# First cross-attention: value and output weights multiplied per head, context rows weighed by the probabilities

## What was changed

Wv and Wo are multiplied per head (`va0`, in the slots of `vt0`, on the transposed x0_v) into `vo_w`; `v0` and its evictions go. After the softmax, `weigh0` multiplies context rows with the transposed probabilities of two head pairs (64 stationary rows, two row halves), ACT copies the result to `OTx`, and `project0` multiplies it with `vo_w` into `Yp`. A copy of the context (`ctxk`) is loaded. Key sums on DVE, key norms on POOL, the conversion of the feed-forward weights, two small products of gains, and the order of the steps are moved around it.

```diff
-    turned0, valued0 = (lambda p: [("vt0", p)] if p < NP else []), (lambda p: [("v0", p, j) for j in both])
-    early = [("k0", i) for i in range(8)] + turned0(0) + turned0(1)
-    for p in range(NP - 1):
-        early += valued0(p) + turned0(p + 2)
-    early += [("kt0", 0), ("kt0", 1)] + valued0(NP - 1)
+    early = [("k0", i) for i in range(8)] + [("va0", i) for i in range(8)] + [("kt0", 0), ("kt0", 1)]
     turned1, valued1 = (lambda g: [("vt1", g)]), (lambda g: [("v1", p, j) for p in (2 * g, 2 * g + 1) for j in both])
     late = [("kt0", i) for i in range(2, 8)] + [("q0", i) for i in range(NP)]
-    late += turned1(0) + turned1(1) + valued1(0) + turned1(2) + valued1(1)
+    weighed = lambda u: [("w0", u, l) for l in both]
+    late += weighed(0) + turned1(0) + weighed(1) + weighed(2) + weighed(3) + turned1(1) + valued1(0) + turned1(2) + valued1(1)
     rope = [(name, u) for u in range(NU) for name in ("qr", "qp", "qn")]
     behind = [("v1", 4, 0), ("va", 0), ("v1", 4, 1), ("v1", 5, 0), ("vt1", 3), ("v1", 5, 1)] + valued1(3)
     rest = [("k1", i) for i in range(4)] + [("q1", i) for i in range(NP)]
...
@@ -374,16 +377,17 @@
                 wait_copied(g, "k0", i)
                 g.tensor_tensor(ksq[:, i, :], raw, raw, ALU.mult).then_inc(k_sq, 1)
 
-            g.wait_ge(d_f0, 16)
-            for c in range(N_F0):
-                cut = slice(768 * c, 768 * c + 768)
-                g.tensor_copy(W0[:, cut], raw0.bitcast(I8)[:, cut]).then_inc(f0_cvt, 1)
             g.wait_ge(k_rs, 1)
             for i in range(8):
                 t, q = i % 2, i // 2
                 raw = kraw[:, t, 4 * q:4 * q + 4, :]
                 g.tensor_tensor(raw, raw, krs0[:, t, 4 * q:4 * q + 4].unsqueeze(2).broadcast_to([P, 4, HD]),
                                 ALU.mult).then_inc(k_norm, 1)
+            g.wait_ge(d_f0, 16)
+            g.wait_ge(ln_done, NT)
+            for c in range(N_F0):
+                cut = slice(768 * c, 768 * c + 768)
+                g.tensor_copy(W0[:, cut], raw0.bitcast(I8)[:, cut]).then_inc(f0_cvt, 1)
 
...
@@ -467,18 +471,17 @@
                                   skip_group_check=True)
                 last.then_inc(step_mm, 1)
 
-            def turned0(p):
-                if p == 0:
+            def values0(i):
+
+                at = step("va0", i)
+                if i == 0:
                     pe.wait_ge(d_xv, 16)
-                if p < NP:
-                    values_turned("vt0", p, xv_w)
-
-            def values0(p):
-                if p % 4 == 0:
-                    pe.wait_ge(d_xo[p // 4], 16)
-                for half in range(2):
-                    values_out("v0", p, half, xo_w, p, False)
-                turned0(p + 2)
+                if i % 4 == 0:
+                    pe.wait_ge(d_xo[i // 4], 16)
+                for l in range(2):
+                    last = mm(ps[:, at, l * D:(l + 1) * D], xv_w[:, 2 * i + l, :], xo_w[:, 2 * i + l, :], start=True, stop=True,
+                              skip_group_check=True)
+                last.then_inc(step_mm, 1)
 
...
+            def weigh0(u):
+
+                pe.wait_ge(U1.pt_ready, u + 1)
+                at = [step("w0", u, l) for l in range(2)]
+                if u == 0:
+                    pe.wait_ge(d_ctxk, 16)
+                for t in range(NT):
+                    for j in range(2):
+                        for l in range(2):
+                            rows = slice(64 * l, 64 * l + 64)
+                            o = ps[:, at[l], :].rearrange("p (q t j m) -> p q t j m", q=2, t=NT, j=2)[:, :, t, j, :]
+                            last = mm(o, ctxk[rows, 2 * t + j, :], PTx[rows, u % 2, :, t, j * T:(j + 1) * T], start=True, stop=True,
+                                      skip_group_check=True)
+                            if (t, j) == (1, 1):
+                                last.then_inc(step_mm, 1)
+
+            def project0(u):
+
+                for l in range(2):
+                    wait_copied(pe, "w0", u, l)
+                if u == 0:
+                    pe.wait_ge(y_read, 2)
+                for l in range(2):
+                    for q in range(2):
+                        for t in range(NT):
+                            last = mm(Yp[:, t, :], OTx[:, u % 2, l, q, t * P:(t + 1) * P], vo_w[:, 4 * u + 2 * q + l, :],
+                                      start=u == 0 and l == 0 and q == 0 and t == 0, stop=u == NU - 1 and l == 1 and q == 1,
+                                      skip_group_check=True)
+                last.then_inc(y_done if u == NU - 1 else U1.o_done, 1)
+
...
-            turned0(0)
-            turned0(1)
-            pe.wait_ge(a0_vbd, 1)
-            for u in range(4):
-                t, hf = divmod(u, 2)
+            values0(0)
+            values0(1)
+
+            def turn0(u):
+
                 pe.wait_ge(U0.p_ready, u + 1)
...
-                values0(2 * u)
-                if u + 2 < 4:
-                    score0(u + 2)
...
-                if u < 3:
-                    values0(2 * u + 1)
-                else:
-                    for i in range(2):
-                        cross_keysT0(i)
+
+            def project0_self(u):
+                t, hf = divmod(u, 2)
...
+            pe.wait_ge(a0_vbd, 1)
+            turn0(0)
+            values0(2)
+            weigh0_self(0)
+            score0(2)
+            turn0(1)
+            project0_self(0)
+            values0(3)
+            weigh0_self(1)
+            score0(3)
+            values0(4)
+            turn0(2)
+            project0_self(1)
+            values0(5)
+            weigh0_self(2)
+            values0(6)
+            turn0(3)
+            project0_self(2)
+            values0(7)
+            weigh0_self(3)
+            for i in range(2):
+                cross_keysT0(i)
+            project0_self(3)
...
-            weigh_pairs(U1, 1, 0)
+            weigh0(0)
+            pe.wait_ge(r_rq, 2)
             turned1(0)
+            weigh0(1)
+            turn_pairs(U1, 2)
+            project0(0)
+            weigh0(2)
+            turn_pairs(U1, 3)
+            project0(1)
+            weigh0(3)
+            project0(2)
+            project0(3)
             turned1(1)
-            for u in range(2, NU):
-                turn_pairs(U1, u)
-                weigh_pairs(U1, 1, u - 1)
-            weigh_pairs(U1, 1, NU - 1)
...
+            turned0(0)
+            values0_copy(0)
+            values0_copy(1)
+            values0_copy(2)
+            turned0(1)
+            exp0(2)
+            values0_copy(3)
+            act.wait_ge(k_red, 8)
+            act_(kss[:], kss[:], ACT.Ln, scale=1.0 / HD, bias=eps5).then_inc(k_ln, 1)
+            act.wait_ge(k_ln, 1)
+            act_(krs0[:], kss[:], ACT.Exp, scale=-0.5).then_inc(k_rs, 1)
+            act.wait_ge(d_const, N_CONST)
+            act_(gqk_c, gq_c, ACT.Copy, scale=gk_c).then_inc(gains, 1)
+            act_(qkw_c, qw_c, ACT.Copy, scale=kw_c).then_inc(gains, 1)
+            values0_copy(4)
+            turned0(2)
+            exp0(3)
+            values0_copy(5)
+            values0_copy(6)
+            turned0(3)
+            values0_copy(7)
+
             def turned_keys(i):
                 n, b, _ = STEP_AT["kt0", i]
                 act.wait_ge(step_mm, n + 1)
                 act_(kT0[:, 2 * i:2 * i + 2, :].rearrange("p h n -> p (h n)"), bank(b), ACT.Copy, scale=gqk_c).then_inc(step_free[b], 1)
...
+            def weighed(u):
+                if u >= 2:
+                    act.wait_ge(U1.o_done, u - 1)
+                for l in range(2):
+                    step_copy(OTx[:, u % 2, l].rearrange("p q n -> p (q n)"), ("w0", u, l))
+
+            weighed(0)
             exp_pairs(U1, 2)
             exp_pairs(U1, 3)
             turned1(0)
+            weighed(1)
+            turned_pairs(U1, 2)
+            weighed(2)
+            turned_pairs(U1, 3)
+            weighed(3)
             turned1(1)
-            for u in (2, 3):
-                turned_pairs(U1, u)
 
...
+            for u in range(2):
+                key_sums(2 * u + 4)
+                key_sums(2 * u + 5)
+                divide0(u + 1)
+                weighed0(u)
+                front0(u + 2)
+            divide0(3)
+            weighed0(2)
+            weighed0(3)
...
```

More of the change, by code:

```diff
@@ L66, in step_order @@
     fixed = dict(KEY_BANK)
+    fixed.update((("w0", u, l), l) for u in range(NU) for l in both)
+    fixed["vt1", 0] = 7
     fixed.update(zip(rope, (0, 1, 7, 4, 5, 3, 0, 1, 7, 4, 5, 0)))
@@ L181, in build @@
         xk_w, xv_w, xo_w = view(S1, 0, H * HD), view(S1, 2048, H, HD), view(S1, 4096, H, D)
+        vo_w, ctxk = view(S3, 0, H, D), view(S3, 4096, CB, P)
         x1v_w, x1o_w, x1k_w, up_w = view(S1, 0, KV, HD), view(S1, 1024, H, D), view(S1, 5120, KV, HD), view(S1, 6144, NU, 4, P)
@@ L214, in build @@
         silu_b = view(OT, 0, 2, CN)
+        OTx = OT[:].rearrange("p (s l q n) -> p s l q n", s=2, l=2, q=2)
         OTu = OT[:].rearrange("p (s t h m) -> p s t h m", s=2, t=NT, h=4)
```

(49 more changed lines are left out.)

## The computation

```python
x = _layernorm(x + _L0_attn_ref(x, ...))            # self-attention, 16 heads of 16
def _L0_xattn_ref(hidden_states, encoder_hidden_states, Wq, Wk, Wv, Wo, gq, gk):
    q = (hidden_states @ Wq).reshape(B, Sq, H, D)
    k = (encoder_hidden_states @ Wk).reshape(B, Skv, H, D)
    v = (encoder_hidden_states @ Wv).reshape(B, Skv, H, D)
    q, k = rmsnorm(q, gq), rmsnorm(k, gk)
    attn = jax.nn.softmax(jnp.einsum('bqhd,bkhd->bhqk', q, k) * scale, axis=-1)
    out = jnp.einsum('bhqk,bkhd->bqhd', attn, v).reshape(B, Sq, H * D)
    return out @ Wo
x = _layernorm(x + _L0_xattn_ref(x, ctx_1024, ...))
```

## The kernel as it stood

| | |
|---|---|
| time, median of 3 (us) | 246.72 (246.01 to 247.25) |
| profiled execution's time (us) | 247.39 |
| its span, slowest core (us) | 245.6 |
| spans of the 8 cores (us) | 243.3 to 245.6 |
| PE, PEld busy (us) | 219.3, 159.8 |
| DVE, ACT, POOL busy (us) | 140.7, 116.2, 53.6 |
| the chain that ended last | PE 59%, DVE 20%, ACT 13%, DMA 3% |
| granted clock | 0.991 to 0.997 of full speed |

### One profiled run, no edit

The page is one execution under the profiler, slowest core; times in us unless marked ns, Lnnn a source line. Parts: engine busy times, 40 slices in busy tenths (PEclk is TensorE's granted clock), DMA queues, the critical chain, the costliest instruction groups (busy, mean ns, idle before and its releaser), DMA issues.

```text
span 245.6 us, 4478 instructions; the slowest of 8 cores (243.3 to 245.6 us)
## 1 busy us (share of the span) xinstructions
PE 219.3 (89%) x1826; PEld 159.8 (65%) x1831; DVE 140.7 (57%) x306; ACT 116.2 (47%) x218; POOL 53.6 (22%) x58
## 2 busy tenths in 40 slices
PE   3689899799999999999998898999999799988990
PEld 2442655466876666598575465878887698754990
DVE  1175576776666791655679777584424327725345
ACT  2013433445332561656539687536763464443452
POOL 1666246480000000000000000033430060392001
PEclk9999999999999999999999999999999999999996
DMA  6999930000999699200000000640000000000001
GB/s 170 270 350 332 336 141 1 4 0 0 319 274 332 278 286 307 96 0 0 4 0 4 1 3 0 165 191 0 3 0 0 0 3 3 1 3 0 0 0 43
DMA packets 3476, 24.06 MB, mean 98 GB/s; under 512 B 544, under 2 KB 1024, under 8 KB 2176
## 3 DMA queue, kind: packets, MB, share of 16 engines
q1 hardware_dynamic: 3456, 23.78, 30.1%
HBM read 23.50 MB, written 0.26 MB: 97 GB/s over the span
## 4 chain that ended last, share of the span: by engine, by line
PE 59%; DVE 20%; ACT 13%; DMA 3%; issue 3%; SPq 0%; DVEq 0%
PE ps L466 7%; PE ps L714 7%; PE ps L505 6%; PE ps L843 4%; PE ps L920 4%; PE ps L574 4%; PE ps L553 4%; DMA S<-in_x_k 3%; PE ps L728 3%; PE ps L885 2%; PE ps L854 2%; PE ps L455 2%; DVE kss L1322 2%; ACT S L1131 2%; PE ps L440 2%
## 5 line engine op out<-in xcount | busy, mean ns | idle before, releaser
L954 ACT ACTIVATE S<-ps 128x512 f32<-128x512 f32 x36 | 21.4, 593 | 38.7 <-PE ps L440 13.9
L391 POOL TENSOR_TENSOR S_r<-S,S_r 128x1024 fp32r<-128x1024 f32 x4 | 9.6, 2393 | 120.4 <-ACT S_r L1209 120.4
L466 PE MATMUL ps<-S,VT 128*64 128x256 f32 x256 | 31.3, 386 | 0.9 <-ACT VT L954 0.9
L466 PEld LDWEIGHTS ps<-S,VT 128*64 128x64 f32 x256 | 17.0, 136 | 11.2 <-issue 3.2
L714 PE MATMUL ps<-HL_r,S_r 128*128 128x256 f32 x136 | 18.4, 284 | 1.2 <-ACT HL_r L1096 1.0
L714 PEld LDWEIGHTS ps<-HL_r,S_r 128*128 128x128 f32 x136 | 17.0, 189 | 2.1 <-issue 1.7
L505 PE MATMUL ps<-first,S 128*128 128x256 f32 x64 | 15.0, 386 | 0.3 <-ACT first L958 0.3
L574 PE MATMUL ps<-S,PT 128*64 128x256 f32 x128 | 15.1, 383 | 0.0
L553 PEld LDWEIGHTS ps<-S 128*64 128x64 f32 x384 | 12.2, 137 | 3.9 <-issue 3.9
L843 PE MATMUL ps<-OT,S 128*128 128x256 f32 x64 | 14.5, 379 | 0.0
L553 PE MATMUL ps<-S 128*64 128x64 f32 (+1 forms) x384 | 13.9, 225 | 0.5 <-issue 0.3
(11 more groups left out here) (219 smaller groups left out, 430.3 us busy)
## 6 DMA issues: line engine op xcount, KB each, us to landing
S<-in_x_q SPq DMA_DIRECT2D x2, 2048.0 KB, 16.4
S<-in_x SPq DMA_DIRECT2D x1, 3072.0 KB, 14.2
S<-in_l_o SPq DMA_DIRECT2D x1, 3072.0 KB, 25.5
S<-in_x_o SPq DMA_DIRECT2D x2, 1024.0 KB, 15.7
S<-in_l_comp SPq DMA_DIRECT2D x1, 2048.0 KB, 14.5
S<-in_f SPq DMA_DIRECT2D x1, 2048.0 KB, 9.9
S<-in_x_k SPq DMA_DIRECT2D x2, 512.0 KB, 9.9
S<-in_x_v SPq DMA_DIRECT2D x1, 1024.0 KB, 13.6
```

What stands on the lines that cost most here:

```text
L391: g.tensor_tensor(x1q_lo[:, :, cut], x1q_w[:, :, cut], x1q_hi[:, :, cut].bitcast(F32), ALU.subtract).then_inc(q1_wlo, 1)
L466: last = mm(ps[64 * l:64 * l + 64, b, j * D:(j + 1) * D], x, o_w[:, 2 * p + l, :], start=True, stop=True, skip_group_check=True)
L954: act_(dst, bank(b), ACT.Copy).then_inc(step_free[b], 1)
```

## A guess before measuring

PE (TensorE) was taken to bound both places the change acts; -16 us in the first self-attention and about +14.5 us in the first cross-attention were netted to -1.6 us, giving 245.1 us, likely 242.5 to 248.5.

## On the chip

The kernel now needs 6.2% more time.

The changed kernel took 261.85 us (261.77 to 262.41, 4 runs) against 246.99 us before (246.01 to 247.37, 4 runs): ratio 1.0615, 95% interval 1.0571 to 1.0659. It is 14.9 us slower, where 245.1 us was forecast and 248.5 us was the top of the range.

A forecast was written before the change was run, and what follows sets the result against it.

The forecast's parts named there:

- early term: First self-attention: without each head pair's folding step it ends some 15 us earlier, the norm about 1 us more; sum -16 us.
- no longer stands ahead of the transposes: Norm after the first self-attention: the eighth folding is gone from ahead of its transposes, about 1 us more gained.
- late term: First cross-attention: four units of new weighing plus projection replace four weighings of 1.88 us; sum about +14.5 us.
- the weighing: First cross-attention, per unit: 16 products of 64 rows by 128 columns, paired on row halves, 1.75 us instead of 1.88.
- A projection: First cross-attention, per unit: 8 products of 256 columns, sixteen records, 3.8 us added.
- strongest way to slower: First cross-attention: 128-column products don't pair, a unit's weighing costs 3.4 us, four add 7 us: 252 us; slower overall 0.20.

## Looking back

### Why the prediction was wrong

It forecast 245.1 us by a sum of -16 us in the first self-attention and +14.5 us in the first cross-attention. Measured were 261.85 us. The step that failed is not a term of that sum, it is what all the terms stood on: each was a duration read at a granted clock of 1.00, and the change was taken to leave the clock alone. (The two terms as stated add up to -1.5 us; the forecast used -1.6.)

- **The main cause.** The changed kernel loses TensorE's full clock on most cores: on core 0 of the traced execution it is granted 0.81 of 2.4 GHz from 50.6 to 209.8 us. Two neighbouring cores (0 and 1, 2 and 3, 4 and 5, 6 and 7) fell together in every execution. A core that falls so ends 17 to 19 us later: in one and the same execution cores ended at 240.8 to 241.7 us with their clock and at 258.5 to 260.1 us without. As the slowest core sets the time, one fallen pair is enough. When the kernel before does fall, it loses as much (261.6 to 265.1 us), but run beside the changed kernel it had 3 of 44 pairs down where the changed kernel had 24 of 28.

- **What in the change does it.** The best-supported answer is a gap. The change took the last folding (the product of a head pair's values with its output weights) out of the first layer norm, so that TensorE stands idle there for 1.29 us and then starts the queries, full-width products without a pause; 12 of the 15 long falls that traces can place came 4.1 to 5.0 us after a core's first query. With four spare products put into that gap and nothing else changed, 2 of 6 executions and 4 of 24 pairs fell and the median was 244.22 us, against 7 of 7, 24 of 28 and 262.1 us for the changed kernel beside it. With the foldings' time put back into the self-attention, but the gap left as it is, 20 of 24 pairs fell and it took 274.54 us, so it isn't how much was taken out ahead of the norm. With the weight conversion alone moved as in the change, the kernel before took 248.31 us and 1 of 20 pairs fell, so that move alone isn't it; with 7 MB of loads held back until the queries were over a core still fell at 50 to 52 us. A second such place is the change's as well: a wait of 1.85 us for a softmax and then the projections; one traced pair fell there instead, at 81 us.

- **What stays open.** The comparison that names the gap is of one set of runs. The gap is neither needed for a fall nor enough for one. In another set, whose traced low spells lasted 15.2 us at most, the clock fell to 0.81 at 52 to 54 us with the gap filled too, for 4.3 and 6.7 us. Two of the long falls came at 19 and 21 us, in a part that the kernel before shares. And the kernel before itself waits 1.36 us near 45 us, ahead of products of 128 and of 64 stationary columns, without a fall in its trace. So what is shown is that the spare products made the long falls rare in that set; why an idle spell ahead of dense work should do it, and what decides whether a fall lasts 4 or 159 us, isn't shown.

- **The early term was right.** It said that the self-attention would end some 15 us earlier and the norm give 1 us more. The self-attention's sum was ready at 42.5 us for 57.7, and the queries began at 47.29 us for 63.32: 16.03 us. The remark that the eighth folding "no longer stands ahead of the transposes" was counted as a gain; that folding was also what kept TensorE at work through the norm, and the prediction put the loss of it at nothing.

- **The late term was too dear.** From the first query to the feed-forward's first product, a core at full clock took 52.5 us (47.17 to 99.69) for 39.8 before (63.32 to 103.15): +12.7 us, not +14.5. The mis-sized part is the weighing, in which context rows are multiplied with the probabilities, two products at a time on the two row halves of TensorE. It was counted as 16 products a unit at 0.11 us, 1.75 us; the code has eight (the two head pairs are one product of 128 columns), and a unit starts 1.09 us ahead of what follows it (80.75 to 81.84), 0.14 us each. The row halves do run together: a product of as many columns on all rows took 0.24 us (20 records in 2.35 us). A projection was put at 3.8 us and took 3.55 (82.34 to 85.89).

- **The net without a long fall.** In the set of runs in which no core stayed at the low clock, the changed kernel took 245.15 us for 247.33 before, ratio 0.9906 (0.9876 to 0.9937). The forecast of 245.1 us, a gain of 1.6 us, is close to that, in part by luck: the weighing and the projections were cheaper than it said, waits dearer, and by their mean clocks both kernels of that set lost a little to short spells at 0.81 (6 to 7 us on cores 0 to 3 in the trace of the changed one). On cores at full clock the two terms as measured give -16.0 and +12.7, a gain of 3.3 us.

- **The other side was looked for in the wrong place.** The strongest way to slower was said to be row halves that don't pair, 252 us. The page before showed PEclk at 9 in nearly every slice, and the spans of eight cores within 2.3 us; nothing in it told how near the clock was to falling. But the prediction named no clock at all, and a range from 242.5 to 248.5 us had no room for it. The row halves did pair, as said above, so that way to slower didn't come about.

The Trainium skill has a rule that bears on this, in "TensorE: Matmul & The Clock Gate", Part 1 (the HAM clock gate): a peak-current limiter takes a die to 13/16 of the clock, 1.95 GHz, once three of its cores run dense matrix products, and holds it while the load lasts. The level agrees with the 0.81 of these rows. The rest differs here: pairs of cores fell and not dies, the kernel before ran dense products on all eight cores at 0.99, and the clock came back after some 159 us in the midst of dense work.

### What to carry to other kernels

Taking work out of a stretch can cost more than it saves, by way of the clock: here 17 to 19 us on a core, for some 3 us gained. Before work is taken out, see which of it filled a wait ahead of a long run of full-width products, and try something else there, even products that nobody reads: four of them brought the median from 262.1 to 244.2 us in one set of runs. In a set in which the clock didn't stay low, they brought nothing (245.5 for 245.2 us). And look at the granted clock of every core and of several executions, since even modest odds of a fall on each pair make the slowest core slow nearly every time: with 9 of 20 pairs fallen, all 5 executions were slow.

### What the runs showed of the hardware

- The granted clock has a level of 0.81 besides full speed, neither 1.2 nor 2.4 GHz. In the sets with slow cores a fall has much the same length wherever it begins: 50.6 to 209.8 us on core 0 of the changed kernel, 19.2 to 178.9 us on a core that fell early, 81.0 to 240.1 us on one that fell late, 62.5 to 222.2 us with the foldings put back; 158.5 to 159.9 us in all 15 that were traced (where the loads were held back, with some 10 us at 0.50 inside).
- That length isn't fixed: in another set the traced spells at 0.81 lasted 4.3 to 15.2 us. In one execution with the gap filled (270.15 us) cores 2 and 3 had a mean clock of 0.82 over 268 us, where a stay of 159 us leaves about 0.88; it wasn't traced, and by that mean the stay was far longer.
- Two cores fall together (0 and 1, 2 and 3, 4 and 5, 6 and 7) in every execution on record, and neighbouring pairs of the same die keep the full clock: 260.1 us beside 240.8 us.
- How easily it falls for long differs between sets of runs of the same program: 13 of 16, 0 of 24 and 24 of 28 pairs for the changed kernel, the latter two on a chip listed under one number.
- With the loads held back, TensorE stood idle from 72.3 to 80.7 us on core 1, of a pair that hadn't fallen. It was granted 0.50, that is 1.2 GHz, from about 75 us on, and full clock again at about 85 us, after some 5 us of work:

```profile
72.00:76.00 4.00, 0.29 (x6) 0.09 (x2) 3.40 (x7) 2.12 (x4) 0.00 (x0) 0.89 0.98 311
76.00:84.00 8.00, 3.29 (x16) 2.50 (x18) 1.09 (x3) 0.60 (x1) 0.00 (x0) 0.50 0.98 294
84.00:92.00 8.00, 8.00 (x55) 6.81 (x54) 0.00 (x0) 3.15 (x6) 0.00 (x0) 0.91 1.02 301
```

- Products of 64 stationary rows by 128 columns, in pairs on the two row halves, took 0.14 us each.
